# GpSimd's probabilities moved inside a layer norm, a ScalarE copy moved ahead of the exponentials, and VectorE's selection passes moved around norm parts

## The edit

ScalarE's copy of the attention output (`o_sb`) is issued ahead of the four exponentials, not behind them. On VectorE, `l0_xn` of group 0 moves behind the feed-forward products, the final sums of the tile before (group 1) move ahead of the gate product of `nxt`, and in group 2 the parts of the norm are put at other places among the selection passes. On GpSimd, the norm's product with gamma (`l0_norm_gain`) becomes a function of its own and stays where it was, while the sum with beta and the sum into `x1` move behind the two products of the probabilities `pr`. No operation is added or removed.

```diff
@@ ScalarE, step
+                if prv and not after(i):
+                    unit(act, p_o, i, g - 1)
+                    unit(act, g_osg, i, g - 2)
+                    unit(act, c_o, i, g - 2, 5, 5)
+                    copy(o_sb, bank[:, 6:8, 256:512]).then_inc(c_o, 1)
                 if now:
 
                     unit(act, v_soft, i, g, 2, N_SOFT)
...
-                if prv and not after(i):
...
@@ VectorE, step
-                if g == 0 and tile2:
-                    l0_xn(i + 2)
                 if now:
                     unit(dve, p_a, i, g)
...
+                if g == 0 and tile2:
+                    l0_xn(i + 2)
                 if g == 3 and tile1:
                     x_low(i + 1)
...
                 if g == 2 and tile1:
+                    some(1)
                     l0_norm(i + 1, 1)
-                if g >= 0:
+                    some(1)
+                elif g >= 0:
                     some(2)
...
-                if g == 2 and tile1:
-                    l0_norm(i + 1, 2)
                 some(2)
-                if nxt:
-                    unit(dve, c_th, i, g + 1)
-                    r = sg[(g + 1) % GROUPS]
-                    stt(r, r, 1.0, bank[:, 7, :], ALU.add, ALU.mult).then_inc(v_sg, 1)
                 if g == 1 and has_before(i):
...
+                if nxt:
+                    unit(dve, c_th, i, g + 1)
+                    r = sg[(g + 1) % GROUPS]
+                    stt(r, r, 1.0, bank[:, 7, :], ALU.add, ALU.mult).then_inc(v_sg, 1)
                 if g == 1 and tile1:
                     l0_hlow(i + 1)
                 if g == 2 and tile1:
+                    l0_norm(i + 1, 2)
+                some(len(top))
+                if g == 2 and tile1:
                     l0_norm(i + 1, 3)
-                some(len(top))
@@ GpSimd
+            def l0_norm_gain(j):
+                reached(pool, z_v, j, VZ, 4)
+                tt(norm[:], norm[:], rows[:, 1, :], ALU.mult).then_inc(z_g, 1)
...
                 else:
-                    reached(pool, z_v, j, VZ, 4)
-                    tt(norm[:], norm[:], rows[:, 1, :], ALU.mult).then_inc(z_g, 1)
                     reached(pool, z_g, j, GZ, 3)
                     tt(norm[:], norm[:], rows[:, 2, :], ALU.add).then_inc(z_g, 1)
...
@@ GpSimd, step
                 if g == 2 and tile1:
-                    l0_norm(i + 1, 1)
+                    l0_norm_gain(i + 1)
                 if nxt:
                     unit(pool, c_es, i, g + 1)
...
                     tt(p, p, small[:, 2, :, None].to_broadcast([P, GH, M]), ALU.mult).then_inc(g_pr, 1)
+                if g == 2 and tile1:
+                    l0_norm(i + 1, 1)
                 if prv:
```

More of the change, by code:

```diff
@@ L1732, in _ @@
             l0_norm(0, 0)
+            l0_norm_gain(0)
             l0_norm(0, 1)
```

## What the kernel has to compute

```python
# layer 0, feed-forward: top 102 of 1024 values, then a layer norm with gamma and beta
z = x_flat @ ternary_quant(W_syn).T + b_syn
topv, _ = jax.lax.top_k(z, k)
hidden = jnp.where(z >= topv[:, -1:], jax.nn.relu(z), 0.0)
out = hidden @ ternary_quant(W_out).T + b_out
ffn0 = layernorm(x + out, gamma, beta)
...
# layer 1, attention: 16 heads, T = 1024, M = 64 slots
es, enz = jnp.exp(s), jnp.exp(-z)          # z = cumlogsumexp(s)
ok = enz * jnp.einsum('bhtj,bhjm->bhtm', A, es)
qv = jax.nn.softmax(ok, axis=-1)
W2 = jnp.einsum('bhtm,bhjm->bhtj', qv * enz, es)
o = jnp.einsum('bhtj,bhjd->bhtd', W2, v)
o_g = o_n * (g * jax.nn.sigmoid(g))
...
x = x + attn0(xn) + ffn0(xn)               # layer 0
x = x + attn1(xn) + ffn1(xn)               # layer 1, on the layer norm of the new x
```

## The kernel as it stood

| | |
|---|---|
| time, median of 3 | 1390.88 us (1390.24 to 1390.91) |
| the profiled execution, its own time | 1388.25 us |
| its span | 1386.5 us |
| TensorE matmul (PE), busy | 1306.3 us, 94% |
| VectorE (DVE), busy | 1226.7 us, 88% |
| GpSimd (POOL), busy | 816.6 us, 59% |
| ScalarE (ACT), busy | 664.3 us, 48% |
| mean granted TensorE clock | 0.991 |
| chain that ended last | PE 61%, DVE 20%, issue 9%, POOL 6%, ACT 3% |
| MAX8, 128x1024 (L1228) | 208 times, mean 1221 ns |
| MATCH_REPLACE8, 128x1024 (L1225) | 192 times, mean 1209 ns |

### One profiled run, no edit

The page is one execution under the profiler, slowest core; times in us unless marked ns, Lnnn a source line. Parts: engine busy times, 40 slices in busy tenths (PEclk is TensorE's granted clock), DMA queues, the critical chain, the costliest instruction groups (busy, mean ns, idle before and its releaser), DMA issues.

```text
span 1386.5 us, 29934 instructions
## 1 busy us (share of the span) xinstructions
PE 1306.3 (94%) x10284; PEld 954.1 (69%) x10284; DVE 1226.7 (88%) x1844; ACT 664.3 (48%) x1932; POOL 816.6 (59%) x914
## 2 busy tenths in 40 slices
PE   5787889999999999999999999999999999999997
PEld 2333457777777777777777667777777777777776
DVE  7899989989899999999898999899998989898453
ACT  4367644445444445444454444454544444444544
POOL 4004846665656657566656566675756665656764
PEclk9999999999999999999999999999999999999999
DMA  9260000000000000000000000000000000000000
GB/s 313 92 217 0 8 1 9 1 13 1 11 0 4 8 4 8 4 8 0 11 1 13 1 5 9 6 8 4 8 0 11 0 11 0 4 5 5 1 5 5
DMA packets 20941, 28.20 MB, mean 20 GB/s; under 512 B 2854, under 2 KB 18906, under 8 KB 19852
## 3 DMA queue, kind: packets, MB, share of 16 engines
q1 hardware_dynamic: 20876, 27.36, 5.9%
HBM read 23.16 MB, written 4.19 MB: 20 GB/s over the span
## 4 chain that ended last, share of the span: by engine, by line
PE 61%; DVE 20%; issue 9%; POOL 6%; ACT 3%; DMA 0%; DVEq 0%; POOLq 0%; SPq 0%; ACTq 0%
PE bank L537 53%; DVE zbuf L1225 4%; DVE top L1228 3%; PE bank L706 3%; DVE arena L1495 2%; PE bank L728 1%; PE bank L838 1%; DVE arena L1241 1%; DVE arena L1344 1%; DVE norm L1257 1%; POOL arena L1800 1%; PE bank L733 1%; DVE w_f L1415 1%; POOL norm L1688 1%; POOL norm L1686 1%
## 5 line engine op out<-in xcount | busy, mean ns | idle before, releaser
L926 ACT ACTIVATE arena<-bank 128x512 f32<-128x512 f32 (+3 forms) x400 | 230.6, 610 | 405.2 <-PE bank L838 297.4
L537 PE MATMUL bank<-arena 128*128 128x128 f32 (+3 forms) x2944 | 371.9, 283 | 3.6 <-DVE arena L1529 2.3
L537 PE MATMUL bank<-w_f,x_f 128*128 128x512 f16 x1536 | 356.5, 381 | 4.8 <-DVE arena L1566 2.2
L537 PEld LDWEIGHTS bank<-arena 128*128 128x128 f32 (+2 forms) x2944 | 315.0, 183 | 30.1 <-issue 5.8
L1228 DVE MAX8 top<-zbuf 128x8 f32<-128x1024 f32 x208 | 254.0, 1221 | 10.3 <-issue 0.3
L537 PEld LDWEIGHTS bank<-w_f,x_f 128*128 128x128 f16 x1536 | 145.5, 98 | 168.0 <-ACT arena L926 8.2
L1225 DVE MATCH_REPLACE8 zbuf<-top,zbuf 128x1024 f32<-128x1024 f32 x192 | 232.1, 1209 | 0.6 <-issue 0.3
L1785 POOL TENSOR_TENSOR arena<-arena 128x512 f32<-128x512 f32 x64 | 81.5, 1274 | 184.1 <-DVE arena L1495 184.1
L1534 DVE RECIPROCAL arena<-csum 128x256 f32<-128x256 f32 x64 | 111.3, 1739 | 0.0
L1166 ACT ACTIVATE arena<-arena,small 128x64 f32<-128x64 f32 x256 | 85.5, 336 | 42.8 <-DVE small L1599 42.8
L1763 POOL TENSOR_SCALAR small<-small 128x4 f32<-128x4 f32 x64 | 12.4, 194 | 148.8 <-ACT arena L1121 147.5
(11 more groups left out here) (247 smaller groups left out, 2427.5 us busy)
## 6 DMA issues: line engine op xcount, KB each, us to landing
wo<-in_u SPq DMA_DIRECT2D x4, 512.0 KB, 5.5
x_in<-in_u SPq DMA_DIRECT2D x16, 128.0 KB, 2.0
w_f<-in_wqT SPq DMA_DIRECT2D x2, 1024.0 KB, 5.9
w_f<-in_wvT SPq DMA_DIRECT2D x2, 1024.0 KB, 9.9
arena<-in_wkT SPq DMA_DIRECT2D x2, 1024.0 KB, 4.7
xy_scratch<-wo SPq DMA_DIRECT2D x4, 512.0 KB, 10.5
wo<-in_woT SPq DMA_DIRECT2D x1, 2048.0 KB, 8.3
xy_in<-xy_scratch SPq DMA_DIRECT2D x16, 128.0 KB, 2.0
```

The costliest lines, as they stand in the source:

```text
L537: return pe.matmul(o, lhsT, rhs, start=start, stop=stop)
L926: return act.activation(o, i_, ACT.Copy, scale=scale)
```

## Measured

The edit saved 0.96% of the run time.

| | time, median | runs |
|---|---|---|
| before | 1390.29 us (1388.32 to 1390.91) | 5 |
| changed | 1376.96 us (1375.16 to 1377.67) | 5 |
| ratio | 0.9904, 95% interval 0.9889 to 0.9918 | |

The change saves 13.3 us, or 1.0%. The profiled execution of the changed kernel has a span of 1375.6 us, against 1386.5 us before.

A forecast was written before the change was run, and what follows sets the result against it. TensorE was taken to bound the kernel. Per tile +0.6 - 0.15 - 0.3 made +0.15 us, about +2 us in 15 tiles, less 1.6 us for l0_xn: 1391.3 us, no change within 0.2%, range 1380 to 1400.

The forecast's parts named there:

- TensorE bounds the kernel, so a move pays where TensorE waits: Whole kernel: TensorE is busy 94% of the span, a tile takes 76.2 us, so only its waits can be won.
- TensorE gains about 0.75 us in the third group: Third group: GpSimd's probabilities end at 606.9 us instead of 607.65, so TensorE's transposes start about 0.75 us sooner.
- the wait on the clamped exponentials: Third group: 0.4 us that TensorE lost just before its 0.65 us wait for the probabilities.
- It waits instead at L578, its transpose of the norm's rows: Third group, 3 us later: TensorE arrives 0.75 us sooner at L578 and waits for VectorE's last norm part.
- That transpose starts about 0.6 us later than before: L578, at 611.30 us before: the last norm part ends at 611.9 us, so it starts about 0.6 us later.
- GpSimd's product with gamma: Third group: starts 1.1 us later, since a MAX8 (1.22 us) now precedes VectorE's L1257.
- VectorE's last norm part: Third group: the part (0.81 us) ends at 611.9 us instead of 610.7, after GpSimd's result at 611.0 instead of 609.85.
- The slower end of the range, 1400 us: The later transpose reaches VectorE's selection passes and returns whole at L565, 0.6 us in 15 tiles; slower had chance 0.35.
- Moving l0_xn takes back 1.6 us once: First group: moving l0_xn takes back 1.6 us of waits on L1566, set against about +2 us in 15 tiles.
- The early copy is worth 0.15 us a tile and the final sums 0.3 us: Second group: the copy frees the projection, perhaps 0.15 us; L1241 loses the sums ahead of it and gains 0.3 us.
- If the norm ends in time for L578, the 0.75 us stay and the time is about 1376 us: Third group, the faster case: TensorE keeps its 0.75 us, about 1376 us; faster had chance 0.35.

## Looking back

### Why the prediction was wrong

The prediction was 1391.3 us, no change, with a range of 1380 to 1400 us; the kernel took 1376.96 us.

**The main cause of the gain is outside the third group.** TensorE bounds the kernel, and three moves outside that group (ScalarE's copy ahead of the exponentials, `l0_xn` behind the feed-forward products, the final sums ahead of the gate product) took away delays of TensorE in the first and second group. With these three alone the kernel took 1379.08 us, a ratio of 0.9912 of the 0.9904 that the whole change reached; with the third group's part alone it took 1388.76 us (0.9987). The largest single one is `l0_xn`, which stood ahead of VectorE's product for which TensorE's projection in the first group waits: moved alone, 1382.24 us (0.9954). The final sums moved alone gave 1386.15 us (0.9973) and ScalarE's copy alone 1387.96 us (0.9981).

Step by step:

- *TensorE bounds the kernel, so a move pays where TensorE waits.* Right: nine usual tiles, with the same 630 weight loads each, take 75.40 us instead of 76.17, and by the starts of these loads the gain comes at a few places where TensorE depended on another engine.
- *TensorE gains about 0.75 us in the third group.* Right: 0.66 us by the starts of its weight loads. Of its terms, the wait on the clamped exponentials was put at 0.4 us; in the tile that was read it is 0.29 us.
- *It waits instead at L578, its transpose of the norm's rows.* The mechanism was right. Between 300 and 1285 us of the trace, weight loads of L578 waited 8.0 us for that norm in 11 tiles; before, none did.
- *That transpose starts about 0.6 us later than before.* This step failed. Measured from L1599, VectorE's reduction ahead of the norm, L578 comes 10.15 us later, against 10.16 us before: the delay is zero. By the same measure GpSimd's product with gamma came 0.63 us later and not 1.1 us, and VectorE's last norm part ended 0.53 us later and not 1.2 us, which the 0.6 us that the transpose had to spare could take up. The prediction kept the 0.90 us that VectorE's L1257 (subtract the mean, multiply by the deviation) took before. But 0.5 us of them were waiting: L1257 started while a GpSimd sum (L1786) was running (600.95 to 602.22 us) and ended 0.15 us behind it. After the MAX8 it meets nothing and takes 0.40 us. With L1257 put back ahead of the MAX8 it took 0.87 us, L578 came 10.61 us after L1599, and the kernel took 1383.61 us (0.9955). A smaller part of the delay went by the early copy: with the third group's part alone GpSimd's clamp waited 0.25 us for ScalarE, and L578 came 10.29 us after L1599. The slower end of the range, 1400 us, was built on the same late transpose and falls with it.
- *Moving l0_xn takes back 1.6 us once.* Mis-sized: moved alone it gives 0.34 us in each usual tile by the transposes of the second group, 0.47 us by the tile's end, and about 6.4 us of the kernel. The list of waits named VectorE's feed-forward product (L1566) only twice, but the cost showed as later starts of TensorE's loads, in the first group's projection (0.17 us) and at the second group's transposes L728. And the instruction itself (L1204) was 0.57 us shorter at its new place, for the same reason as L1257: before, it started 0.22 us into a GpSimd product (L1770) and ended 0.15 us behind it. How much of the gain is the shorter instruction and how much the later place, no run separates.
- *The early copy is worth 0.15 us a tile and the final sums 0.3 us.* Right in size: 0.09 us for the copy alone, 0.15 us at its projection once l0_xn is moved too, and 0.25 us at layer 0's output matmuls with the sums.
- *If the norm ends in time for L578, the 0.75 us stay and the time is about 1376 us.* The kernel took 1376.96 us, but by luck: the norm does not end in time, L578 waits 0.7 us, and the gain comes from the other moves.

The rows of the kernel before on which the failed step rests:
```profile
600.95 1.27 POOL L1786 TENSOR_TENSOR arena<-arena 128x512 f32<-128x512 f32 x1
601.14 0.42 DVE L1599 TENSOR_REDUCE small<-arena 128x4 f32<-128x256 f32 x1
...
601.47 0.90 DVE L1257 TENSOR_SCALAR norm<-norm,mv,rs 128x256 f32<-128x256 f32 x1
```

With the delay of L578 at zero and l0_xn at 0.34 us the sum is -0.34 - 0.15 - 0.25 = -0.74 us a usual tile, against -0.77 us measured. The six other tiles gained more, 6.4 us together.

The same conflict is still there on the way to L578, and the prediction took it for the instruction's own length: VectorE's last norm part (L1269) starts 0.07 us after GpSimd's next product (L1674) and takes 0.81 us, in the usual tiles of both kernels; in the last tile, where no such product runs, it takes 0.41 us. These 0.4 us are a part of the 0.7 us that L578 waits. No run moved L1674.

What stays open is whether the third group's part adds anything on top of the three moves. The ratios 0.9904 and 0.9912 overlap in their intervals. Per tile it is nothing in the nine usual tiles (0.77 with it, 0.80 without it), and 0.4 to 0.6 us in four tiles around the start of a sequence; why it pays there was not tried.

### What to carry to other kernels

- A duration read from a trace can hold a wait that no idle column shows. Before it is carried to a new place, look at its minimum and median over the run (before the change, L1257: 406 and 900 ns; L1204: 395 and 966 ns): if they differ by a factor of two, ask what runs beside the slow ones.
- Where the busiest engine is fed by one that is also nearly full, look for an operation with a late reader that stands ahead of one with an early reader: here that move, `l0_xn`, was the largest single gain. Look for it by the starts of the bound engine's instructions, not by the waits alone.
- A wait that is removed inside a relay between engines can come back at the next handover, as here at L578. To price such a move, measure the relay from end to end.

### What the runs showed of the hardware

VectorE's tensor-scalar of 128x256 f32 with input and output in SBUF takes 0.40 us alone. In these traces, if it starts while a GpSimd tensor-tensor is running, it ends 0.15 us behind that one's end, and its record shows one long busy stretch. In the kernel before, this held for L1257 in all 15 tiles in which such an operation was running (0.46 us with 0.30 left, 0.90 us with 0.75 left, 1.16 us with 1.01 left), for L1204 in all 13 (0.97 us with 0.82 left) and for L1269 (0.81 us with 0.66 left). By the Trainium skill, page "SBUF — State Buffer", section "Who interferes with whom", VectorE's `tensor_scalar` can run in a mode that needs the ports it shares with GpSimd, and whichever issues first holds them for its whole instruction while "the other fully blocks". This trace agrees for a GpSimd operation that came first: VectorE's instruction never ended before it, but 0.15 us behind it.

It also goes the other way. GpSimd's clamp (L1798) takes 1.09 us in the third group, but 1.98 us in the second group of the changed kernel, where it starts while VectorE's L1236 (two inputs in SBUF, 1.28 us) is running:
```profile
656.15 1.28 DVE L1236 SCALAR_TENSOR_TENSOR zbuf<-zbuf,thr 128x1024 f32<-128x1024 f32 x1
656.38 1.98 POOL L1798 TENSOR_SCALAR arena<-arena 128x256 f32<-128x256 f32 x1 [1.75 <-ACT arena L1178]
```
L1236 ends at 657.43 us and the clamp at 658.36 us, 0.93 us later. In the kernel before, the clamp of that group starts 0.71 us into L1236, takes 1.50 us and also ends 0.93 us behind it; in all 15 tiles of either kernel it is 0.92 to 0.93 us, wherever in L1236 the clamp starts. No weight load of TensorE waits for it in that group, so no cost shows, and no run here moved it.
